# Placing the output projection of layer 0's attention behind the second scoring phase

## The edit

In layer 0's loop body `out_project(i - 2)` moves from ahead of `phase(2 * i + 4)` to behind `mask_weights(i, 1)`. Nothing else is changed; the other three layers use another loop body.

```diff
                 if i + 1 < B:
                     mask_zeros(i + 1, 1)
+                phase(2 * i + 4)
+                mask_weights(i, 1)
                 if i > 1:
                     out_project(i - 2)
-                phase(2 * i + 4)
-                mask_weights(i, 1)
                 if i + 1 < B:
                     turn_maxima(i + 1)
```

## The computation

```python
def _L0_xattn_ref(queries, keys, values, Wq, Wk, Wv, Wo):
    q = _split_heads(queries @ Wq, 16)
    k = _split_heads(keys @ Wk, 16)
    v = _split_heads(values @ Wv, 16)
    scores = einsum('bhqd,bhkd->bhqk', q, k) / sqrt(8)
    scores = where(scores == 0, -1e30, scores)      # layer 0 alone masks zeros
    attn = softmax(scores, axis=-1)
    out = einsum('bhqk,bhkd->bhqd', attn, v)
    return out.transpose(0, 2, 1, 3).reshape(B, S, 128) @ Wo
...
x = x + _L0_xattn_ref(_layernorm(x), ctx_1024, ctx_1024, Wq, Wk, Wv, Wo)
```

## Where the time went without the edit

| | before |
|---|---|
| median of 3 runs | 664.05 us |
| the profiled execution, its own time | 667.92 us |
| its span in the trace | 666.1 us |
| PE busy | 583.4 us (88%) |
| DVE busy | 440.1 us (66%) |
| ACT busy | 301.1 us (45%) |
| POOL busy | 204.3 us (31%) |
| mean granted TensorE clock | 0.962 |

### One profiled run, no edit

One profiled execution on the slowest core, in us unless ns is written; L12 is line 12 of the kernel. 1 busy time (PEld: TensorE's weight loads), 2 busy tenths in 40 slices (PEclk: granted clock), 3 DMA queues, 4 the chain that ended last, 5 costly groups with the idle time before them and its releaser, 6 DMA issues.

```text
span 666.1 us, 17661 instructions
## 1 busy us (share of the span) xinstructions
PE 583.4 (88%) x7057; PEld 377.8 (57%) x7057; DVE 440.1 (66%) x1205; ACT 301.1 (45%) x520; POOL 204.3 (31%) x323
## 2 busy tenths in 40 slices
PE   5888895589999988888998989899799899899893
PEld 4466662268656654265775555677366466466452
DVE  5777748686545546976755656575876876776772
ACT  2233331011244433535553683555477486486472
POOL 6514131111421030023104845211430530430563
PEclk9899989689999998899997999999999999899998
DMA  6690008000600000000001118001231231231220
GB/s 151 186 297 2 2 2 273 22 15 9 253 1 3 1 2 0 0 1 1 2 3 37 37 35 264 29 2 33 82 93 57 54 94 50 65 90 43 62 54 18
DMA packets 45298, 40.42 MB, mean 61 GB/s; under 512 B 13107, under 2 KB 36695, under 8 KB 45088
## 3 DMA queue, kind: packets, MB, share of 16 engines
q1 hardware_dynamic: 40304, 29.87, 14.4%
q0 software_dynamic: 3584, 8.76, 5.4%
q10 hardware_dynamic: 1328, 0.66, 0.4%
HBM read 30.71 MB, written 8.81 MB: 59 GB/s over the span
## 4 chain that ended last, share of the span: by engine, by line
PE 70%; DVE 14%; issue 5%; ACT 5%; DMA 3%; POOL 1%; DVEq 0%; POOLq 0%; ACTq 0%
PE psum L2020 8%; PE psum L1994 7%; PE psum L645 7%; PE psum L655 6%; PE psum L2004 5%; PE psum L706 5%; PE psum L622 4%; PE psum L570 3%; PE psum L924 2%; PE psum L716 2%; ACT scr L393 2%; PE psum L1438 2%; PE psum L725 2%; DVE scr L1117 2%; DMA scr<-y_d,rowi 1%
## 5 line engine op out<-in xcount | busy, mean ns | idle before, releaser
L393 ACT ACTIVATE scr<-psum 128x1024 f32<-128x1024 f32 x64 | 65.6, 1025 | 104.7 <-PE psum L676 42.2
L1555 ACT ACTIVATE b1r<-big 128x512 f32 x160 | 87.9, 621 | 36.4 <-DVE be L1761 29.9
L494 DVE TENSOR_REDUCE Mp<-psum 128x8 f32<-128x1024 f32 x64 | 77.9, 1221 | 19.4 <-PE psum L667 10.0
L645 PE MATMUL psum<-scr 32*128 32x256 f32 x512 | 73.6, 407 | 12.0 <-ACT scr L393 6.6
L368 POOL TENSOR_TENSOR scr<-KT,hmask 128x256 f32<-128x256 f32 x64 | 39.6, 645 | 133.3 <-DVE scr L1357 42.1
L655 PE MATMUL psum<-Qa,scr 32*128 32x128 f32 x1024 | 75.2, 285 | 0.5 <-ACT scr L393 0.5
L570 PE MATMUL psum<-fill,identb 128*128 128x512 bf16 x242 | 64.7, 408 | 0.0
L655 PEld LDWEIGHTS psum<-Qa,scr 32*128 32x128 f32 x1024 | 62.9, 188 | 2.2 <-DVE Qa L476 0.8
L645 PEld LDWEIGHTS psum<-scr 32*128 32x128 f32 x512 | 45.9, 187 | 30.8 <-issue 20.6
L1914 DVE COPY scr<-psum 128x512 f32<-128x512 f32 x48 | 33.2, 692 | 37.8 <-PE psum L2004 37.3
L2004 PEld LDWEIGHTS psum<-ident,scr 128*128 128x128 f32 x232 | 24.6, 141 | 47.4 <-issue 25.9
(11 more groups left out here) (408 smaller groups left out, 1238.4 us busy)
## 6 DMA issues: line engine op xcount, KB each, us to landing
y_d<-scr SPq DMA_DIRECT2D x36, 130.0 KB
big<-in_L_ffn_W SPq DMA_DIRECT2D x2, 2048.0 KB, 9.5
big<-in_L_ffn_W SPq DMA_DIRECT2D x8, 512.0 KB, 9.7
big<-in_L_ffn_W SPq DMA_DIRECT2D x1, 4096.0 KB, 13.8
b1r<-in_L_ffn_b SPq DMA_DIRECT2D x1, 2048.0 KB, 10.3
scr<-y_d,rowi POOLq DMA_INDIRECT x36, 2.9
scr<-in_ctx SPq DMA_DIRECT2D x1, 512.0 KB, 5.1
x<-in_x ACTq DMA_DIRECT2D x1, 512.0 KB, 5.8
```

The costliest lines, as they stand in the source:

```text
L393: act.activation(PT[i % 2][:, c, :], pair(WU), ACT.Exp, scale=SCALE).then_inc(S(f"exp{c}"), 1)
L494: dve.tensor_reduce(Mpe[:, :, :, :, c, DH], pair(2 * c).rearrange("p (r b j k) -> p r b j k", r=2, b=2, j=2), AX.X, ALU.max, negate=True). ...
L645: ins = pe.matmul(bank[2 * e + r][:, 2 * P * c:2 * P * c + 2 * P], QT[rows, c, i, :], Km[rows, i % KB, c, :, :].rearrange("p v k -> p (v k)"),
L1555: ins = act.activation(W2d[d % len(W2d)][:, F * u:F * u + F], W2[k.layer][:, bass.ds(e * F, F)], ACT.Copy)
```

## Expected

The prediction took layer 0's TensorE-ScalarE ring, 7.53 us a turn, as the bound, with VectorE's ring of 6.8 to 7.0 us next. Six turns at 0.6 us gave 664.05 - 3.6 = 660.4 us, range 659.0 to 662.5 us.

## Measured

The kernel now needs 0.82% less time.

| | before | after |
|---|---|---|
| median | 663.50 us (22 runs, 659.66 to 667.98) | 657.69 us (22 runs, 656.06 to 664.86) |
| ratio, 95% interval | 1 | 0.9918 (0.9897 to 0.9939) |
| the profiled execution, its own time | 667.92 us | 656.91 us |
| its span, mean granted clock | 666.1 us, 0.962 | 655.2 us, 0.968 |
| a middle turn of the loop | 7.53 us | 6.83 us |

A forecast was written before the change was run, and what follows sets the result against it.

The forecast's parts named there:

- Where the phase would start: TensorE, layer 0's loop: the phase starts at about 56.65 instead of 57.36 us, the mask of the weights 0.7 us earlier.
- The gain of a turn: Layer 0's loop: a 7.53 us turn falls to VectorE's 6.8 to 7.0 us, gaining 0.5 to 0.7 us; 0.6 taken.
- a ring of VectorE: Layer 0's loop: VectorE, nearly full from shifted queries to next maximum, limits a turn to about 6.8 to 7.0 us.
- the price of the projection in it: At its new place, mostly hidden, the projection stands ahead of the transposed maxima and adds 0.42 us to the ring.
- the output transposes' wait for the residual sum: Layer 0's loop: the transposes now wait for the same turn's residual sum, which may take another 0.1 us.
- the prediction's sum: Old place: projection's wait for ScalarE's copy and its 0.42 us delay the phase; moving brings the mask 0.7 us earlier.
- The last turn: Last of six projecting turns: wait 0.65 instead of 0.21 us, first group's exponential the next limit; gain 0.6 us.
- The base of 664.05 us: Whole kernel before the change: the time from which the forecast subtracts 3.6 us.
- The gain of the loop: Layer 0's loop: six projecting turns, 0.6 us each, 3.6 us in all.
- the step from the loop to the whole kernel: Behind the loop nothing waits for anything but its output, so the loop's 3.6 us is the whole kernel's gain.
- The other side: Denser TensorE brings two further 7.5 us stretches at 0.68 clock, 2.4 us each: 665.2 us; slower by over 0.3%: 0.06.

## Review

### Why the prediction was right in its mechanism and too small in its number

**Main cause, shown.** The output projection, with its wait for ScalarE's copy, stood between TensorE's zero mask and the phase whose scores the exponential needs. Behind the mask of the weights it is off that stretch: a middle turn takes 6.83 us instead of 7.53. With three of the six turns moved, those three took 6.83 us and the unmoved middle ones 7.53 in the same execution, so the gain goes with the move, turn by turn. Turns 2 to 7 became 4.56 us shorter, the tail of the attention 0.29 us longer, and a gain of 4.27 us is left.

**Where the phase would start** was right. The prediction put it at 0.52 us behind the start of the zero mask; the trace has 0.53.

**The gain of a turn was mis-sized.** The prediction gave a span of 0.5 to 0.7 us, from a ring of VectorE of 6.8 to 7.0 us, and took 0.6 for each of five turns. It was 0.70. The terms of that ring add up to 7.00 us: 1.99 from the phase to the shifted queries, 0.42 for the projection between them, 4.59 from there to the end of the next maximum; no row stood behind the 6.8. In the kernel after they are 2.26 us with the projection, whose slot there is 0.28 us (54.58 to 54.86), then 4.31 us, since VectorE's idle 0.18 us is gone, and 0.25 us from the maximum to the phase that waits for it. That is 6.82 us, the turn. So the ring does sit at the limit, and the price of the projection in it was too high.

The prediction also set aside up to 0.1 us for the output transposes' wait for the residual sum. That chain is on the path too, and with a second projection at the new place every turn became 0.21 us longer. But this chain, VectorE's ring and the exponential's end within 0.1 us of each other, so it took nothing back. Five turns at 0.1 us are 0.5 us of the miss.

**The split of a turn's gain.** With ScalarE's two copies swapped, so that the one for the projection comes first, and the projection left in place a turn took 7.25 us: the wait was 0.28 us, the slot 0.42. Both were on the path, as the prediction's sum had it.

**The last turn** was taken at 0.6 us. It gave 1.04 us up to its second exponential and lost 0.29 in the tail, where the chain of waits now holds the moved projection (0.28 us): 0.75 us net.

**Where the time left the range.** The forecast was 660.4 us, and the median 657.69 is 2.7 us lower. Three terms make this up. The base of 664.05 us came from 3 runs; over 22 it is 663.50, 0.55 us less. The gain of the loop was taken as 3.6 us and was 4.27, 0.67 us more. Both together give 663.50 - 4.27 = 659.2 us, just inside the range of 659.0 to 662.5. The last 1.5 us come from the step from the loop to the whole kernel, the one that failed most: the prediction said that nothing behind the loop waits for anything but its output, and put everything outside the loop at nothing. Whether these 1.5 us belong to the change stays open. The loop's 4.27 us lie inside the interval of the measured difference (4.0 to 6.8 us), so the rest may be no more than the spread of the runs.

What the traces show is where such amounts sit. The granted clock stands at its lower level, 1.2 GHz for 2.4, in some stretches and not in others. Ahead of the loop, where both kernels issue the same instructions, the kernel before ran 28 to 35 us at 0.51 and the kernel after at 1.00. It cost 2.2 us in that pair: VectorE's first maxima (26.36 and 25.64 us) were 0.7 us apart, turn 1's second exponential (44.06 and 41.13 us) 2.9 us. Behind the attention the two executions drift apart by another 3.7 us. By the starts of VectorE's same instructions all but 0.1 us of it arises where one or both of the kernels have the reduced clock. Three stretches of the kernel before have no counterpart in the kernel after: 133.8 to 137.3 us at 0.51, 249.9 to 253.3 and 574.2 to 577.6 us at 0.50. They cost 1.5, 0.7 and 1.3 us. The last one lies in this pair of stretches of the same work, before and after, with rounded borders:

```profile
557.00:602.00 45.00, 42.39 (x568) 25.68 (x566) 32.89 (x101) 26.82 (x53) 14.74 (x16) 0.96 0.25 70
```
```profile
547.00:591.00 44.00, 41.26 (x568) 25.49 (x570) 32.79 (x101) 26.98 (x53) 14.77 (x16) 1.00 0.25 70
```

Over the 22 runs of the kernel after, the mean granted clock went from 0.959 to 0.977 and the time from 664.9 to 656.1 us. The Trainium skill, "TensorE: Matmul & The Clock Gate", section "What's actually happening", says that the gate's window is free-running and does not reset when a kernel starts. The traces agree with it so far: of six profiled executions with the same instructions ahead of the loop, four had the drop at 28 us and two did not.

That the median gained by the clock is not shown. In 36 runs of the kernel before the median of the mean granted clock was 0.968, and in the 22 of the kernel after it was 0.968 too; where in the kernel the lower clock falls these means do not tell. Six matmuls that nobody reads, put into the two idle gaps ahead of the loop, left no drop at 28 us in either profiled execution (the kernel after had none without them). The kernel before was then 1.4 us faster by the ratio (0.9979, 0.9952 to 1.0006), which is not clear of zero, and the two filled kernels' medians were 5.3 us apart. So it stays open whether the 1 to 1.5 us beyond the loop are chance, or whether starting the rest 4.3 us earlier changes where the clock falls.

**The other side.** Two further stretches of reduced clock in the loop, which would have brought 665.2 us, did not come: in all eight profiled executions of these kernels the granted clock was full from 40 to 88 us, at 6.83 us a turn as at 7.53. The price put on one such stretch, 2.4 us, was near: the drop at 28 us cost 2.2.

### What to carry to other kernels

In an engine that works in order, a small instruction that is nobody's next input costs its slot and its wait, here 0.42 + 0.28 us a turn, as long as it stands ahead of one that is. Move it to where the engine waits anyway, and then check what it released: here the residual sum and what follows it became the path, and the new place has no slack left. Read such a gain from the turns of the trace, and give the whole kernel's time a range for the clock besides.

### What the runs showed of the hardware

A projection of 128 columns in f32 held the next instruction up for 0.42 us at the old place and 0.28 us at the new, and a second one directly behind it added only 0.22 us at the old place and 0.21 at the new: the cost of a matmul between others is not read from one interval.

The granted clock fell to half for 6.8 us at about 28 us into four of the eight profiled executions. In the kernel before TensorE had been busy 6.33 of the 8 us ahead of the drop, with no gap over 0.9 us; in the kernel after it had been busy 6.11 of the same 8 us, with a gap of 1.0 us, and the clock stayed full. With three turns moved it was 6.11 us and 1.0 us too, and the clock fell. The drop cost the kernel before 2.2 us.
